# Moving GpSimd's skip product one turn later, behind a wait for VectorE's addition, in a chunked state-space kernel

**Profiler page.** How to read it: one execution, slowest core, us unless ns; L and a number is a source line. 1 busy time by engine, 2 the same in 40 slices (tenths; PEclk the granted TensorE clock), 3 DMA queues, 4 the chain that set the end, 5 groups by cost and what they waited for, 6 DMA issues and landing times. The chain is left out here.

```text
span 5698.1 us, 66627 instructions
## 1 busy us (share of the span) xinstructions
PE 5579.6 (98%) x16152; PEld 2641.1 (46%) x16152; DVE 5337.9 (94%) x7057; ACT 3731.3 (65%) x4615; POOL 2463.4 (43%) x2139
## 2 busy tenths in 40 slices
PE   8999999999999999999999999999999999999998
PEld 3444444444444444444444444444444444444443
DVE  7999999999999999999999999999999999999997
ACT  5666666666666666666666666666666666666664
POOL 3444444444444444444444444444444444444443
PEclk9999999999999999999999999999999999999998
DMA  2212112122121121221211212212112122121120
GB/s 70 19 14 19 18 18 19 17 16 20 15 19 18 15 21 17 16 20 15 19 18 15 20 15 18 20 15 19 17 16 21 15 18 20 15 19 17 16 19 12
DMA packets 158545, 106.68 MB, mean 19 GB/s; under 512 B 121024, under 2 KB 121024, under 8 KB 158016
## 3 DMA queue, kind: packets, MB, share of 16 engines
q1 hardware_dynamic: 158016, 100.71, 19.3%
HBM read 42.63 MB, written 16.78 MB: 10 GB/s over the span
## 5 line engine op out<-in xcount | busy, mean ns | idle before, releaser
L496 POOL TENSOR_SCALAR room<-total,limit 128x1024 f32<-128x1024 f32 x1024 | 1190.5, 1163 | 3140.1 <-DVE conv L1266 498.0
L754 ACT ACTIVATE decay<-cum,neg_a 128x1024 f32<-128x1024 f32 x1024 | 1137.5, 1111 | 1451.5 <-PE cum L1068 1445.4
L1078 PE MATMUL state<-sources,tri_upto 128*128 128x512 f32 x4096 | 1955.0, 600 | 60.6 <-DVE term L1415 60.6
L1068 PE MATMUL cum<-step,tri_before 128*128 128x512 f32 x4096 | 1925.0, 592 | 0.1
L1415 DVE SCALAR_TENSOR_TENSOR term<-state,crow,decay 128x1024 f32<-128x1024 f32 x1024 | 1313.3, 1283 | 220.1 <-PE state L1078 208.8
L1425 DVE TENSOR_TENSOR acc<-acc,term 128x1024 f32<-128x1024 f32 x1024 | 1347.5, 1316 | 0.2
L1402 DVE SCALAR_TENSOR_TENSOR sources<-cum,brow,dx 128x1024 f32<-128x1024 f32 x1024 | 1306.0, 1275 | 7.5 <-ACT cum L770 7.5
L1068 PEld LDWEIGHTS cum<-step,tri_before 128*128 128x128 f32 x4096 | 773.6, 190 | 951.0 <-issue 933.3
L770 ACT ACTIVATE cum<-room,pos_a 128x1024 f32<-128x1024 f32 x1024 | 1143.6, 1117 | 98.3 <-POOL room L496 85.4
L1078 PEld LDWEIGHTS state<-sources,tri_upto 128*128 128x128 f32 x4096 | 747.7, 190 | 910.5 <-issue 847.0
L485 POOL TENSOR_SCALAR step<-delta,limit 128x1024 f32<-128x1024 f32 x1024 | 1144.5, 1118 | 43.3 <-DVE delta L1317 43.3
(11 more groups left out here) (127 smaller groups left out, 3643.1 us busy)
## 6 DMA issues: line engine op xcount, KB each, us to landing
hfirst<-hrows SPq DMA_DIRECT2D x496, 64.0 KB, 3.9
xt<-in_x SPq DMA_DIRECT2D x64, 256.0 KB, 2.8
hrows<-term SPq DMA_DIRECT2D x1024, 4.0 KB, 1.7
xres<-in_x SPq DMA_DIRECT2D x64, 256.0 KB, 2.8
out_x<-xres SPq DMA_DIRECT2D x64, 256.0 KB, 2.2
gate_last<-gate SPq DMA_DIRECT2D x512, 0.5 KB, 2.1
hrows<-hrows SPq DMA_DIRECT2D x64, 64.0 KB, 2.3
win<-in_w_in SPq DMA_DIRECT2D x2, 1024.0 KB, 9.1
```

The costliest lines, as they stand in the source:

```text
L496: nc.gpsimd.tensor_scalar(room[:, :], total[:, :], limit[:, s:s + 1], 0.0, ALU.min, ALU.max).then_inc(limited, 1)
L754: nc.scalar.activation(decay[s % 4][:, :], cum[s % 2][:, :], ACT.Exp, scale=neg_a[:, s:s + 1]).then_inc(decay_ready, 1)
L1068: last = nc.tensor.matmul(cum[s % 2][:, cols], tri_before[:, :], step[s % 2][:, cols], start=True, stop=True)
L1078: last = nc.tensor.matmul(state[:, cols], tri_upto[:, :], source[s % 2][:, cols], start=True, stop=True)
```

**Timings so far.**

| | before |
|---|---|
| median time, us | 5702.53 |
| profiled execution, us | 5699.83 |
| its span, us | 5698.1 |
| mean granted TensorE clock | 0.995 |
| TensorE matmul busy | 5579.6 us (98%) |
| VectorE busy | 5337.9 us (94%) |
| ScalarE busy | 3731.3 us (65%) |
| GpSimd busy | 2463.4 us (43%) |

**Reference program.**

```python
x = x + mamba(layernorm(x))        # in_proj, conv of 4 taps, silu, scan in chunks of 128 rows, gate, out_proj
x = x + int8_ffn(layernorm(x))     # int8 quantized 512x512 product

# inside mamba, for each chunk of 128 rows:
A_bar = jnp.exp(d_c[..., None] * A)
BX = d_c[..., None] * B_c[:, :, None, :] * x_c[..., None]
log_A_cum = jnp.cumsum(jnp.log(jnp.maximum(A_bar, EPS)), axis=1)
...
wcum = jnp.cumsum(BX / jnp.maximum(A_cum_sh, EPS), axis=1)
h_chunk = A_cum * wcum / jnp.maximum(A_bar, EPS) + h[:, None] * A_cum
y_c = jnp.einsum('bls,blds->bld', C_c, h_chunk) + D_param * x_c
```

**Patch.** The skip product of the next tile is issued after GpSimd's sum and step of turn 15, no longer after those of turn 14, and a wait stands ahead of it for the addition of the term of turn 14, which VectorE makes in its turn 15.

```diff
                     if s == 0 and prev is not None:
                         finish(prev)
                     if more:
-                        if s == 14:
+                        if s == 15:
+                            pool.wait_ge(added, slot_at(t, 14))
                             skip(nxt)
 
             whole(pool, start, body, finish)
```

**Predicted.** TensorE was taken to bound the kernel, its matmuls busy for 98% of the span. VectorE would gain at most 77 us, partly given back, with near 0 on TensorE's path: 5702 us, range 5692 to 5718 us.

**Effect.** About level: a run takes 0.42% less time than it did.

The changed kernel takes 5679.91 us, the median of five runs (5678.81 to 5680.56); the kernel before takes 5702.8 us beside it (5701.85 to 5705.2). The ratio is 0.9958, with a 95% interval of 0.9947 to 0.9968: 22.9 us faster. The profiled execution of the changed kernel has a span of 5678.8 us, 19.3 us under that of before. Granted clock: 0.996, against 0.995.

The account below looks back on a forecast made before the run.

Parts of the forecast that it names:

- The collision: Turn 14's addition beside the skip product takes 2.42 us, not 1.22; removing this gains VectorE 1.20 us a tile.
- The share given back: After turn 15's addition, the skip delays GpSimd's sum and step; the step meets the next addition, costing 0.6 to 1.1 us.
- On TensorE's own path the sum is near 0.: On TensorE, which bounds the kernel, VectorE's remaining gain of 0.1 to 0.6 us a tile changes the time by nearly nothing.
- The way to a slower kernel: Skip delays the quantization's small operations; scale 0.5 us later idles TensorE 0.3 us a tile, 5722 us; slower, chance 0.19.

**Why the prediction was wrong.**

The time forecast was 5702 us, no change, with 5692 to 5718 us; measured were 5679.91 us, a gain of 22.9 us; a gain of over 0.2% had been given a chance of 0.12.

The main cause of the gain is that the skip product no longer holds up VectorE's addition of turn 14 (1.22 us in place of 2.42 us). VectorE is then 1.1 to 1.2 us earlier at the end of the tile, and TensorE, which bounds the kernel, takes two things from it there that were late: `q_bf`, the quantized rows that it transposes in the next tile's turn 0 (9.0 of the 19.3 us between the two profiled executions), and the `sources` of that turn, behind which its sequencer stops (6.0 us).

**The collision was right, and it is the main cause.** The prediction said that the skip product beside the addition of turn 14 costs VectorE 1.20 us a tile. In the changed kernel that addition takes 1.22 us in place of 2.42 us, and VectorE is 1.1 to 1.2 us earlier at the end of turn 15. With the skip made twice, in its old place and its new one, the addition took 2.43 us again, `q_bf` was as late as before, and the kernel took 5726.85 us: nothing of the gain was left, though about 15 us of this time are what the second skip costs by a late step.

**The share given back was right.** Forecast were 0.6 to 1.1 us by the step beside the next addition; that addition takes 1.97 us, 0.75 us more than alone, and over all tiles 0.32 us a tile are left of the 1.20 us, where 0.1 to 0.6 us were forecast. But it stands behind `q_bf` and the `sources` of turn 0, the two things that TensorE waits for, and so costs no part of the gain.

**The step that failed: "On TensorE's own path the sum is near 0."** On that path the change was worth 19.3 us. The step rested on TensorE having no wait between the skip and the end of the tile, and on `q_bf` being ready 0.25 us before TensorE takes it, read as slack. It was a wait. In the kernel before, the transposes of `q_bf` started 1.87 us behind the start of the four projection matmuls, which take 1.72 us, and the profile shows no idle time ahead of them; only the weight load ahead of them has 0.80 us, where 0.24 us is the rule. With the skip in turn 15 but no wait ahead of it, where TensorE plainly stood for `q_bf` (0.93 us idle shown), the transposes started 0.26 us after `q_bf` was ready: the 0.25 us are what passes between the two even when TensorE stands waiting. In the median of the tiles they are 0.26 us apart in the kernel before and 1.19 us in the changed one. With `q_bf` 1.1 us earlier TensorE lost nothing: the interval from the state matmuls of turn 15 to those of the next turn 0 fell from 5.53 to 5.37 us, about 10 us over 60 tiles. With the transposes moved behind the state matmuls, the kernel before had the changed kernel's time from tile to tile, 87.33 us in place of 87.49 us, and the changed kernel gained nothing by that move. By its whole time the first of these shows no clear gain (5700.76 us against 5706.11 us, ratio 0.9983 to 1.0002), as its stops, told next, added 24.7 us where the kernel before had 13.4 us.

**What was not seen at all:** once in about 8 tiles, in the kernel before partly in two neighbouring ones, TensorE stops where it enters the next tile, and it gets there only when VectorE's `sources` of that tile are ready. With these 1.2 us earlier the stops end 4.2 to 4.8 us after the last state matmuls of the tile, not 5.0 to 5.9 us. They gave 6.0 us of the 19.3 us between the profiled executions, 1.7 us more in the third tile, 1.1 us more by a stretch at half the clock behind one of them, and 17.2 us between the two kernels whose transposes were moved. The kernel before has a median 3 us above its profiled execution, and its count of intervals with a stop (11 in the 56 tiles of the middle, where two other kernels with late `sources`, the one with two skips and the one with its transposes moved, had 14 and 13) may be what varies; that was not shown.

**The way to a slower kernel did not come about, but its first link is real.** The prediction named the skip holding up the quantization's small operations. With the wait, `xn` has started (0.54 us, as before) when the skip comes; the reduction (0.69 us), the scale (0.15 us) and the reciprocal (0.16 us) beside the skip are as long as before. Without the wait the skip goes ahead of `xn`, which then takes 2.56 us, and the kernel takes 5740.36 us. So the wait is no ornament: it sets who is first. And the place counts as well: with the wait but in turn 14, the kernel takes 5756.35 us, as the sum and the step behind the skip run into the next addition.

The Trainium skill, "SBUF — State Buffer", section "Who interferes with whom", has VectorE and GpSimd share one port pair: an instruction with two SBUF inputs contends with a GpSimd instruction that reads SBUF, one in a mode that uses both ports contends with GpSimd, and whoever issues first holds the pair while the other blocks. The traces agree: the addition (two inputs) lost 1.20 us behind the skip, `xn` lost 2.02 us behind it, the skip took 3.32 us behind an addition in place of 2.36 us, and a reduction or a product that reads PSUM lost nothing (0.69 and 1.28 us).

**What to carry to other kernels.**

- A gap between a producer's end and a matmul's start is slack only if it is larger than the same gap where TensorE is seen waiting. Compare starts with starts, at the pitch of the matmuls ahead; idle time of 0.15 us a tile was in no wait of the matmuls, and showed only in the idle time ahead of the weight load (0.80 us in place of 0.24 us).
- An operation off the critical path that collides is best placed by what it must not be ahead of. A wait for the instruction before the one to be spared lets that one start first. The move alone made this kernel 34 us slower, and the wait alone 50 us.
- Removing one collision pays only if what is queued behind the moved operation has a free place too.

**What the runs showed of the hardware.**

The stops of TensorE came in every kernel in nearly the same tiles. Those ahead of the projection's first matmul ended 4.6 to 5.3 us after the event that its cumulative sum ahead of them had waited for: the `sources` 0.76 us after the last state matmuls (ends at 5.4 to 5.9 us, kernel before), 0.45 us ahead of them (4.2 to 4.8 us, changed kernel), or, in the kernel with the wait alone, the step 2.24 us after them (6.8 to 7.3 us). So they look like a fixed delay that starts at that event and is hidden in part by the matmuls already in line. The profile names the sequencer at the line that raises a semaphore in the branch between two tiles (`eng.sem_inc`, line 289); what it does in this time no run here tells.

A stretch of 3.4 us at half the granted clock (0.50, or 1.2 GHz) followed one stop of 2.27 us in the kernel before and three stops of 2.0 to 2.3 us in the kernel with two skips. The changed kernel, with stops of at most 1.2 us, had none there. Other stops of 2.2 and 2.3 us in the kernel before were followed by no such stretch.
